# Graph attention pass: the first head's one-hot products as four 128x128 tensor-scalar instructions in place of one 128x512 product

### What does this kernel compute?

```python
Wh = (x @ W_w + W_b).reshape(N, H, D)              # N = 12500, H = 2, D = 128
s = jnp.einsum('nhd,d->nh', Wh, a_src)
t = jnp.einsum('nhd,d->nh', Wh, a_dst)
e = jax.nn.leaky_relu(s[src] + t[dst], negative_slope=0.2)
m = jax.ops.segment_max(e, src, num_segments=N)
ex = jnp.exp(e - m[src])
denom = jax.ops.segment_sum(ex, src, num_segments=N)
alpha = ex / denom[src]
agg = jax.ops.segment_sum(alpha[:, :, None] * Wh[dst], src, num_segments=N)
```

### What was edited?

In the attention pass, VectorE's product of the one-hots with the first head's t was one tensor_tensor of 128x512 with t broadcast along the free axis. Now it is four tensor_scalar instructions of 128x128, each with t of one chunk as a scalar per partition. The last of the four raises the semaphore. The values are the same.

```diff
@@ -1706,8 +1706,10 @@
                 yield
                 dve.wait_ge(hot, g + 1)
                 dve.wait_ge(t_ready, g + 1)
-                dve.tensor_tensor(scores[:, 0, :, :], onehot[:, j % 4, :, :],
-                                  t_edge[:, j % 4, :, 0:1].to_broadcast([P, GROUP, P]), ALU.mult).then_inc(scored[0], 1)
+                for c in range(GROUP):
+                    last = dve.tensor_scalar(scores[:, 0, c, :], onehot[:, j % 4, c, :], t_edge[:, j % 4, c, 0:1], None,
+                                             ALU.mult)
+                last.then_inc(scored[0], 1)
                 yield
```

### Where does the old version spend its time?

The page is one execution under the profiler, slowest core; times in us unless marked ns, Lnnn a source line. Parts: engine busy times, 40 slices in busy tenths (PEclk is TensorE's granted clock), DMA queues, the critical chain, the costliest instruction groups (busy, mean ns, idle before and its releaser), DMA issues. The chain is left out here.

```text
span 8165.6 us, 139866 instructions
## 1 busy us (share of the span) xinstructions
PE 5867.6 (72%) x26169; PEld 4077.9 (50%) x26170; DVE 5682.2 (70%) x18472; ACT 2503.0 (31%) x8996; POOL 5550.6 (68%) x5466
## 2 busy tenths in 40 slices
PE   5666637999999999997566666666675666666664
PEld 3344425666666666665444444444454444444443
DVE  4889965888888888888655555555555566666666
ACT  0000003888888888885100000000030000000002
POOL 0576754777777777773377777777727777777774
PEclk9555558999999999998887888788797888888886
DMA  0000005333333333335544444444464444444444
GB/s 17 3 3 2 2 20 152 100 99 99 99 99 99 99 99 98 99 99 174 172 118 118 118 119 118 118 119 119 117 204 120 118 120 117 117 120 118 120 118 137
DMA packets 438692, 837.89 MB, mean 103 GB/s; under 512 B 107532, under 2 KB 277648, under 8 KB 438549
## 3 DMA queue, kind: packets, MB, share of 16 engines
q0 software_dynamic: 253440, 658.48, 28.8%
q1 hardware_dynamic: 159585, 152.80, 6.0%
q10 hardware_dynamic: 25591, 25.74, 0.9%
HBM read 741.73 MB, written 94.90 MB: 102 GB/s over the span
## 5 line engine op out<-in xcount | busy, mean ns | idle before, releaser
L1475 POOL DMA_INDIRECT rows_s<-through,wanted_s x3136 | 2973.0, 948 | 992.5 <-issue 930.9
L1986 PE MATMUL part_s<-rows_s,onehot_s 128*128 x6656 | 2187.0, 486 | 1422.8 <-ACTq L1941 1279.7
L1986 PEld LDWEIGHTS part_s<-rows_s,onehot_s 128*128 128x128 f32 x6656 | 1521.0, 239 | 2011.9 <-issue 1755.7
L1475 POOL DMA_INDIRECT rows<-table,wanted x1760 | 1817.8, 1033 | 546.2 <-issue 512.4
L2017 DVE SCALAR_TENSOR_TENSOR acc<-part_s,share,acc 128x256 f32 x1664 | 805.3, 484 | 749.0 <-PE part_s L1986 697.4
L1945 ACT ACTIVATE wanted_s<-row 128x4 int32 x768 | 157.6, 205 | 3755.1 <-DMA rows_s<-through,wanted_s 3161.8
L2020 DVE TENSOR_TENSOR acc<-acc,part_s 128x257 f32 x1664 | 704.0, 423 | 849.8 <-PE part_s L1986 832.6
L1610 ACT ACTIVATE weighted<-rows,weighted 128x128 f32<-128x128 f32 x3520 | 1076.0, 389 | 14.2
L2004 DVE TENSOR_SCALAR onehot_s<-ramp,spot 128x128 f32<-128x128 f32 x3328 | 1042.5, 314 | 0.1
L1658 PE MATMUL part<-weighted,onehot_g 128*128 128x258 f32 x3520 | 1038.0, 423 | 0.0
L784 POOL DMA_INDIRECT list<-moved_w,address_w x416 | 631.0, 1517 | 339.3 <-DVE moved_w L1024 150.4
(11 more groups left out here) (317 smaller groups left out, 6474.2 us busy)
## 6 DMA issues: line engine op xcount, KB each, us to landing
rows_s<-through,wanted_s POOLq DMA_INDIRECT x3136
rows<-table,wanted POOLq DMA_INDIRECT x1760
own<-table SPq DMA_DIRECT2D x14, 896.0 KB, 9.2
x<-total ACTq DMA_DIRECT2D x14, 896.0 KB, 8.4
through<-through_e ACTq DMA_DIRECT2D x14, 896.0 KB, 4.1
own_in_s<-x SPq DMA_DIRECT2D x98, 128.0 KB, 2.8
rest<-own_r_s SPq DMA_DIRECT2D x98, 128.0 KB
rest_m<-rest SPq DMA_DIRECT2D x14, 896.0 KB, 6.9
```

The costliest lines, as they stand in the source:

```text
L1475: pool.indirect_dma_start(out=k.rows[:, at, 0:width], out_offset=None, in_=table[:, :], in_offset=bass.IndirectOffsetOnAxis(ap=k.wanted[:, ...
L1986: pe.matmul(part[:, c, 0:WIDE], onehot[:, j % 4, c, :], k.rows[:, ds(at[c], 1), 0:WIDE], start=True, stop=True).then_inc(summed, 1)
```

### What were the times without the change?

| what | us |
|---|---|
| time, median of 3 runs (lowest, highest) | 8164.72 (8164.65, 8170.69) |
| the profiled execution's own time | 8167.22 |
| its span | 8165.6 |
| attention pass, about | 1390 to 3750 |
| busy in 2500 to 3000: TensorE matmul | 482.48 |
| busy in 2500 to 3000: VectorE | 424.66 |
| busy in 2500 to 3000: ScalarE | 439.39 |
| busy in 2500 to 3000: GpSimd | 386.20 |

### What was predicted before the run?

The prediction took GpSimd's gathers to bound the attention pass: 153 us saved by unstretched gathers, a fifth taken as lost, so 8165 - 125 = 8040, likeliest a little lower, 8030 us, range 8005 to 8110.

### What happened to the run time?

New time over old: 0.9817, so faster.

The changed kernel took 8018.07 us (median of 4 runs, 8016.07 to 8020.68) against 8164.94 us for the kernel before on the same chip (8164.65 to 8170.69): 147 us less, ratio 0.9817, 95% interval 0.9803 to 0.983. The profiled execution took 8016.07 us, its span is 8014.4 us.

The account below looks back on a forecast made before the run.

Parts of the forecast that it names:

- the last 10 us: Whole kernel: the summed forecast of 8040 us was called "likeliest a little lower" and set at 8030 us.
- GpSimd sets the pace, and VectorE's own time is not worth anything: Attention pass: GpSimd takes about 5.36 us per group; VectorE waits 0.82, so shortening its work alone would bring nothing.
- The stretch is 4 x (1033 - 946) ns = 0.35 us per group, 153 us, and goes: Attention-pass gathers: mean falls from 1033 ns to the later passes' median 946, saving 153 us over 440 groups.
- It goes because tensor_scalar is a form that does not hold the gather: First head's product: later passes use 128x128 tensor-scalar instructions and no gather there exceeded 1030 ns, so the stretch should go.
- The product holds the gather because both its inputs are in SBUF: Line 1709's 0.69 us product: two SBUF tensors hold up the gather's first access, stretching one of four to 1.27 us.
- Four in a row might hold as one block, 8235 us: Rival, new products: a 0.85 us block grows the stretch by 0.16 us per group, 8165 + 70; slower given 0.08.
- VectorE's four instructions cost 0.1 to 0.3 us more, which fits its slack: VectorE per group: four take 0.8 to 0.9 us; with the 0.35 us faster pace this fits the 0.82 slack.
- A fifth of the gain is lost to the tighter engines: Attention pass: VectorE keeps only 0.2 to 0.4 us slack, ScalarE and TensorE lose most; gain counted as 125 us.

### Why was the prediction right in time and half right in its reason?

The prediction was 8030 us, range 8005 to 8110; measured were 8018.07. Its sum gave 8165 - 125 = 8040; the last 10 us were taken off without a term, and they happened to go the right way.

**The cause.** The attention pass is paced by GpSimd, whose gathers follow one another without a real wait. In the kernel before, one gather in four started while VectorE's 0.69 us product of the one-hots with t was running, and was stretched from 0.95 to about 1.3 us until that product let go. Cutting the product into four of 128 columns removed that: the gathers lose next to nothing (mean 947 ns). With four tensor_tensor of 128 columns, the old instruction in the new size, the kernel gained as much (147.9 us on another chip). A gather waited only for the one instruction that had been running for some time when it started, by that instruction's rest less 0.13 us, and not for those behind it. A piece of 0.28 us has only a short span in which it can catch a gather. The gathers' busy time fell from 1817.8 to 1666.4 us, 151 us less, and the kernel gained 147.

**GpSimd sets the pace, and VectorE's own time is not worth anything: right.** VectorE got 0.2 us of work more per group and the kernel became 1.8% faster. The gaps between gathers stayed at 546.2 us in total. (The group time of "about 5.36 us" is 4.13 + 1.24 = 5.37 by the prediction's own terms.)

**The stretch is 4 x (1033 - 946) ns = 0.35 us per group, 153 us, and goes: right.** Mean gather after: 947 ns. The prediction took the stretch for about the rest of the product. The rest was 3.13 - 2.68 = 0.45 us in the group it read, and the stretch 0.32: it is the rest less 0.13 us.

**It goes because tensor_scalar is a form that does not hold the gather: wrong.** The prediction read this from the later passes, where such instructions stand and no gather exceeds 1030 ns. But those are of 128 columns too, so that two things differed at once. One tensor_scalar of 128x512 stretched the gathers as well (mean 985 ns) and gave only 92.5 us; four tensor_tensor of 128x128 gave 147.9 us. What frees the gather is the size. Two products of 256 columns lie between: 112.8 us, where 115 were expected from the rest of the first of the two less 0.13 us.

**The product holds the gather because both its inputs are in SBUF: right for the old product.** With the second input read from PSUM and the same 0.69 us, the gathers took 946 ns on average and the kernel 155.4 us less. But it is not the full rule, as the long tensor_scalar with one SBUF tensor and a scalar per partition does it too. The Trainium skill, SBUF — State Buffer, section "Who interferes with whom", states that VectorE shares one read and one write port with GpSimd, as an exclusive lock. It states that VectorE contends in its two-port performance mode (open to tensor_scalar), where the first to issue keeps the pair for its whole instruction, and that an instruction with two SBUF inputs contends with a GpSimd instruction that reads SBUF. By that rule both long forms can hold and the PSUM form does not; the traces agree, with gathers of 1.27, 1.16 and 0.95 us. That this tensor_scalar ran in the two-port mode is argued from its 0.53 ns per column, half of tensor_tensor's 1.04, and not shown. The page also infers that a tensor_tensor does not stall the generation of descriptors; here it stretched an indirect gather by 0.32 us, and the measurement decides. And the gather did not keep VectorE out for its own whole length: the tensor_tensor that builds the one-hots, with both inputs in SBUF, started 0.29 us behind a gather and took its usual 0.68 us.

**Four in a row might hold as one block, 8235 us: did not happen.** The four take 0.89 us together, and the gather inside them 0.95.

**VectorE's four instructions cost 0.1 to 0.3 us more, which fits its slack: right, 0.2.** The slack went from 0.82 to 0.28 us per group: 0.35 to the faster pace and 0.2 to the longer work.

**A fifth of the gain is lost to the tighter engines: wrong, this is the term that was off, by over 20 us.** It stood at 153 - 125 = 28 us. Measured were 151.4 us less of gather time and 147 us less of kernel time (151.2 between the two profiled spans), so next to nothing was lost: VectorE still waits for landing gathers (0.28 us), and GpSimd's pace is the kernel's. With the old product issued some 0.5 us later the gain was 111 and not 148 us. There, too, the difference stands in the gathers: mean 972 ns, and 44 us more of busy time than with the change, with the same gaps. In that kernel VectorE waits about 0.4 us per group for ScalarE and no longer for gathers, but this wait alone is not what it lost, as groups early in the pass had the same wait, no stretched gather, and took 5.00 us. Later groups took 5.10.

**What stays open.** Which access of the gather is held, the reading of its indices or the writing of its descriptors, no run tells. Nor is it shown why an instruction that started under 0.04 us (tensor_tensor) or 0.08 us (tensor_scalar) before a gather does not hold it, though it runs on for some 0.2 us. And in the kernel with the product moved, VectorE and GpSimd both ran at 5.10 us per group with neither waiting for the other by a semaphore; whether the stretched gather sets that pace, or is only kept in step by a chain through VectorE and ScalarE, stays open.

### What carries over to other kernels?

Where GpSimd gathers set the pace, look at the spread of their durations and not only at their mean: one in four at 1.3 us among others at 0.95 means that something on VectorE holds them, and the instruction that spans the gather's start is the suspect; one that starts behind it is not. Cut that instruction into pieces of 128 columns, or read one input from PSUM, and see that VectorE keeps some slack; at 128 columns the form made no difference here. And where two passes are compared to find out what is harmless, check that form and size do not differ together.

### What did the runs show of the hardware?

- The stretch of a gather is the recorded end of the VectorE instruction minus the recorded start of the gather minus 0.13 us, in the kernels with one 128x512 product (0.69 or 0.49 us long) and with two of 128x256. It holds over the offsets that the groups happen to have: gathers that start 0.09 to 0.33 us behind the product in the kernel before (stretched by 0.48 down to 0.25 us), and 0.37 to 0.49 us behind it where it was moved.
- The instruction must have started first. In the changed kernel 233 gathers between 1500 and 3600 us started less than 0.08 us behind one of the four products, among them that of 2502.56 (0.04 us behind the second), and none was stretched by over 0.02 us, where the sum above would give 0.13. Those that started 0.08 to 0.16 us behind one lost up to 0.07 us. With four tensor_tensor the lower edge lay at 0.04 us, so that one 0.10 us behind the first product lost 0.06 us and one 0.19 us behind it nothing.
- A 128x512 tensor_tensor with two SBUF inputs that starts 0.2 to 0.4 us behind a gather leaves it at 946 ns (median), though the two overlap for 0.5 us and more.
- tensor_scalar with a scalar per partition (float32, SBUF to SBUF) took 281 ns for 128 columns and 486 ns for 512, by these medians:

```profile
L1710 DVE TENSOR_SCALAR scores<-onehot_g,t_edge x1760: 272/281/466, 1395.1 to 3594.0; 128x128 f32<-128x128 f32 x196
```

```profile
L1709 DVE TENSOR_SCALAR scores<-onehot_g,t_edge x440: 470/486/554, 1424.2 to 3690.7; 128x512 f32<-128x512 f32 x147
```

The first is of the changed kernel, the second of the one with a single tensor_scalar (ns, min/median/max). That is 205 ns for 384 columns, 0.53 ns each, where tensor_tensor takes (691 - 290)/384 = 1.04. The faster form has some 50 ns more of fixed time, so that at 128 columns the two are alike (283 and 290 ns on average). The Trainium skill, VectorE: DVE Perf Modes, section "The TRN2 errata — SBUF-src ops pay a fixed extra latency per instruction", gives (N + 151)/0.96 ns for a float32 tensor_tensor add of N columns, which is 691 at 512. Estimates by it for 128 and 256 columns are 291 and 424 ns. The traces of these multiplications agree: mean 290, median 424, median 691.
